# Where the ten value blocks of an attention group stand among its beats

**Profile.** The page is one execution under the profiler, slowest core; times in us unless marked ns, Lnnn a source line. Parts: engine busy times, 40 slices in busy tenths (PEclk is TensorE's granted clock), DMA queues, the critical chain, the costliest instruction groups (busy, mean ns, idle before and its releaser), DMA issues.

```text
span 791.1 us, 16084 instructions
## 1 busy us (share of the span) xinstructions
PE 720.3 (91%) x6208; PEld 473.8 (60%) x6208; DVE 535.6 (68%) x654; ACT 440.0 (56%) x798; POOL 490.7 (62%) x187
## 2 busy tenths in 40 slices
PE   3999989898898899899898889898999999999997
PEld 2886654444444444444444444444478988998897
DVE  4677986787777777777778778778126663456453
ACT  3664425677667677666667667767932332324312
POOL 2530799999999999999999999000007431243300
PEclk9999976999999999999999999999999999999999
DMA  8999974417526526615724734700153334322300
GB/s 235 332 337 375 368 238 62 77 49 121 77 56 114 85 60 102 121 32 93 123 39 86 122 49 76 121 30 29 35 174 114 95 108 136 115 73 83 133 27 27
DMA packets 69776, 93.47 MB, mean 118 GB/s; under 512 B 24304, under 2 KB 47184, under 8 KB 69712
## 3 DMA queue, kind: packets, MB, share of 16 engines
q1 hardware_dynamic: 66544, 89.46, 46.0%
q10 hardware_dynamic: 3168, 3.15, 1.4%
HBM read 53.94 MB, written 38.01 MB: 116 GB/s over the span
## 4 chain that ended last, share of the span: by engine, by line
PE 73%; ACT 8%; DVE 7%; DMA 7%; issue 3%; POOL 1%; SPq 1%; DVEq 0%; ACTq 0%; POOLq 0%
PE ps L523 27%; PE ps L710 18%; PE ps L617 16%; ACT ering L873 8%; PE ps L603 5%; PE ps L628 5%; DVE mx L992 5%; DMA xin<-in_L_attn_x 2%; DMA qk_parts<-parts 1%; DMA context<-ctx_sb 1%; DMA per_sum<-one_over_sums 1%; DMA w_raw<-in_L_attn_Wo 1%; PE ps L534 0%; PE ps L696 0%; PE ps L785 0%
## 5 line engine op out<-in xcount | busy, mean ns | idle before, releaser
L992 DVE TENSOR_REDUCE mx<-ps 128x2 f32<-128x1024 f32 (+2 forms) x320 | 350.8, 1116 | 99.6 <-PE ps L603 54.3
L873 ACT ACTIVATE ering<-ps 128x512 f32<-128x512 f32 x576 | 306.9, 613 | 144.0 <-PE ps L603 111.0
L617 PE MATMUL ps<-kst,qst 48*128 48x512 f32 (+3 forms) x768 | 235.2, 409 | 47.2 <-ACT ering L873 30.3
L1151 POOL TENSOR_SCALAR lut_tmp<-idx,lut_b 128x1408 f32<-128x1408 int32 (+1 forms) x45 | 232.5, 5168 | 4.6
L617 PEld LDWEIGHTS ps<-kst,qst 48*128 48x128 f32 x768 | 113.4, 189 | 186.1 <-DVE mx L992 67.8
L628 PE MATMUL ps<-qst,kst 50*128 50x512 f32 (+3 forms) x768 | 222.7, 394 | 0.8 <-ACT ering L873 0.8
L710 PE MATMUL ps<-ering,vg 128*32 128x512 f32 (+3 forms) x1536 | 163.4, 513 | 1.0 <-ACT ctx_sb L879 0.5
L1153 POOL TENSOR_TENSOR wf<-wf,lut_tmp 128x1408 f32<-128x1408 f32 (+1 forms) x45 | 147.8, 3284 | 3.8
L628 PEld LDWEIGHTS ps<-qst,kst 50*128 50x128 f32 x768 | 113.0, 189 | 9.5 <-ACT ering L873 7.4
L891 ACT ACTIVATE gated<-ps 128x512 f32<-128x512 f32 (+1 forms) x48 | 28.6, 596 | 115.0 <-PE ps L523 115.0
L1047 DVE TENSOR_TENSOR hid<-ps,gated 128x512 f32<-128x512 f32 x40 | 27.7, 692 | 81.8 <-ACT gated L891 81.7
(11 more groups left out here) (88 smaller groups left out, 950.2 us busy)
## 6 DMA issues: line engine op xcount, KB each, us to landing
qk_parts<-parts SPq DMA_DIRECT2D x32, 512.0 KB, 7.9
qst<-qk_parts SPq DMA_DIRECT2D x96, 128.0 KB, 4.6
kst<-qk_parts SPq DMA_DIRECT2D x96, 128.0 KB, 6.9
context<-ctx_sb SPq DMA_DIRECT2D x16, 512.0 KB, 6.2
xn_turned<-xt SPq DMA_DIRECT2D x8, 512.0 KB, 7.9
v_rows<-v_sb SPq DMA_DIRECT2D x8, 512.0 KB, 6.7
vg<-v_rows SPq DMA_DIRECT2D x32, 128.0 KB, 6.0
xt<-xn_turned SPq DMA_DIRECT2D x8, 512.0 KB, 3.4
```

Source lines behind the costliest of these rows:

```text
L617: return nc.tensor.matmul(ps_m[i % MBANKS][:, p, o * w:(o + 1) * w], qst[r][rows, heads[o] // PAIR, qb * P:(qb + 1) * P], kst[r][rows, hea ...
L873: nc.scalar.activation(ering[:, u % ERING], unit_bank(r, g, u), ACT.Exp, scale=SCALE).then_inc(exp_done, 1)
L992: nc.vector.tensor_reduce(dst, ps_m[i % MBANKS][:, :, 0:n * w].rearrange("p e (h k) -> p e h k", k=w), AX.X, ALU.max).then_inc(reduced, 1)
L1151: then(nc.gpsimd.tensor_scalar(dst, idx[:, c0:c1], float(v), lut_b[:, v:v + 1], ALU.is_equal, ALU.mult))
```

**Timings so far.**

| what | number |
| --- | --- |
| time, median of 3 (lowest to highest) | 793.72 us (790.68 to 796.85) |
| time of the profiled execution | 792.93 us |
| its span | 791.1 us |
| TensorE busy in matmuls, share of the span | 720.3 us, 91% |
| VectorE busy | 535.6 us, 68% |
| ScalarE busy | 440.0 us, 56% |
| value matmuls (line 710) of all groups, first and last start | 126.3 and 575.6 us |
| exponentials (line 873), count and mean | 576, 613 ns |
| reductions of the maxima (line 992), count and mean | 320, 1116 ns |
| chain that ended last | TensorE 73%, ScalarE 8%, VectorE 7%, DMA 7% |

**Reference program.**

```python
xn = _layernorm(x)                                   # x is (4, 1024, 256)
q, k, v = ((xn @ W).reshape(4, 1024, 16, 16) for W in (Wq, Wk, Wv))
scores = jnp.einsum('bqhd,bkhd->bhqk', q, k)
scores = jnp.where(causal, scores, -jnp.inf)
attn = jax.nn.softmax(scores / np.sqrt(16), axis=-1)
ctx = jnp.einsum('bhqk,bkhd->bqhd', attn, v).reshape(4, 1024, 256)
h = silu(xn @ lut[gate_idx].T) * (xn @ lut[up_idx].T)
return x + ctx @ Wo + bo + h @ lut[down_idx].T
```

**Change tried.** Only the list of places is changed. A group's blocks 0 and 1 both stand after beat 8, blocks 3 and 4 after beat 13, blocks 5 and 6 after beat 16; block 2 stands after beat 10, block 7 after beat 18. Blocks 8 and 9 stay where they were, after beats 1 and 3 of the next group. The place at which ScalarE copies the lower half of the context out of PSUM is worked out from the list and goes from before the group's exponential 18 to before exponential 20.

```diff
-VALUE_BEAT = [6, 8, 9, 12, 13, 15, 17, 19, 21, 23]
+VALUE_BEAT = [8, 8, 10, 13, 13, 16, 16, 18, 21, 23]
```

**After the run.** The edit cost 2.7% of the run time.

The changed kernel takes 814.20 us (median of 4, 812.90 to 815.40), the kernel before 793.74 us (median of 4, 790.68 to 796.85). The ratio is 1.0272, with a 95% interval of 1.0243 to 1.0301: 20.5 us slower. The profiled execution of the changed kernel took 812.9 us, its span is 811.1 us, 20.0 us longer than that of before.

The account below looks back on a forecast made before the run. In the second stage TensorE was taken to have the most work, with waits for exponentials and reductions on its path. Added waits of 20 us less 8 us saved made about 10 us slower: 803 us, 790 to 815.

Parts of the forecast that it names:

- What is removed: Second stage, TensorE: a value block that joins another saves 0.17 us, 3 x 16 x 0.17 = 8 us.
- The step that failed: Second stage, TensorE: products priced at about 1.0 us a beat, 1.03 us a 512-column block, 0.60 us a 256-column block.
- What is added: Second stage waits: 0.35 to 0.45 us per added beat-to-beat place, 0.15 for block 7; 1.3 us a group, 20 us.
- The strongest way to the other side: Second stage: double runs let both engines drain fully, added beat-to-beat places cost next to nothing, 8 us are kept, 786 us.

**Why the time came out as it did, and what the prediction had of it.**

The main cause: the change leaves TensorE in every group a string of five beats (4 to 8) with no value block between them. There TensorE waits for VectorE's reductions (0.72, 0.21 and 0.17 us), and in 13 of the 16 groups its granted clock then falls to the 1.2 GHz level for 3.4 us. The run of blocks 0 and 1, which stands just there, takes 2.94 us in place of 1.89, and the beat before it 1.23 in place of 0.92. That is 1.36 us in each of these groups, in 13 groups 18 us of the 20.5. Shown by three runs: moving block 0 alone, which makes the string, took 814.2 us, as much as the whole change; the change with block 0 put back took 789.0 us; and the change with redundant matmuls in the 0.72 us wait took 799.0 us, 15.2 us faster, with the clock at 1.00 from 200 to 560 us. The redundant matmuls cost 2.2 us by themselves in the kernel before; with these, the fall comes to about 17.4 us, close to the 18.

The Trainium skill, page "TensorE: Matmul & The Clock Gate", section "Part 1: The HAM clock gate", says that a hardware block gates the array's clock by how busy TensorE has been lately, down to half the rate; the run with the redundant matmuls agrees (1.00 with them, 0.50 without). By the rule of its section "Terms" (time at the low clock times what is missing of the clock) a stretch of 3.4 us at 0.50 is estimated at 1.7 us; the 1.36 us that the traces show, in the run and the beat before it, are below that.

Point by point:

- Direction: forecast slower, at 803 us, 790 to 815; measured slower, 814.2 us, twice the loss that was forecast (20.5 against about 10 us) and at the upper edge of the range. That the range held it is in part luck. With the clock held up, with the redundant matmuls in both kernels, the change costs 3.5 us: what the forecast priced came out at a third of its 10 us, and what it did not price is most of the loss.
- What is removed: the prediction took 0.17 us for each block that joins another, from a 512-column block followed after 1.03 us and a 256-column block after 0.60. Right: the joined runs at the full clock took 1.46 us in place of 1.63 and 1.89 in place of 2.06, and the third, in the run with the clock held up, 1.89. In the 13 groups of the changed kernel with a fall the third join saved nothing, since it ran at the half clock.
- The step that failed: the prediction took the products' own time as unchanged. It priced beats and blocks by rows of a stage whose clock was 1.00 (a beat at about 1.0 us of products, a block at 1.03 us), counted waits as lost time only, and put at nothing, without a reason, that the waits would also slow the matmuls behind them. The runs show that this is the loss: TensorE stands still for 3.0 us of a group before and after the change, and is busy for 27.71 us of it in place of 26.06; at the half clock the run of blocks 0 and 1 and the beat before it lose 1.36 us in each of 13 groups, 18 us in all.
- What is added, a term of the wrong size: the prediction charged 0.35 to 0.45 us of waits for each of three added places where a beat follows a beat, and 0.15 us for block 7, 1.3 us a group. It took the average wait of the ten places there were, and raised it for longer strings. The runs show that it depends on which string. With two of the three joins kept and block 0 put back, beats 9 to 13 take 0.2 us a group more than before and beats 14 to 19 with 0 and 1 of the next group the same as before (8.31 against 8.29 us), so the strings of two and three are nearly free, and a group is 0.1 us shorter than before. Only the string of five costs what was charged for one place, 0.43 us with the clock held up; VectorE, at 1.16 us a reduction, runs without a gap in it. Together that is about 0.6 us a group, half of the 1.3 (a group takes about 29.05 us where the prediction reckoned with 28, which changes little).
- The strongest way to the other side, that the engines drain in the double runs and the 8 us are kept, at 786 us, is close to what the change with block 0 put back does: 789.0 us. But of the 4.3 us that this is under the kernel before only some 2 are the groups' own: beats 9 to 13 took back 0.2 of the 0.34 us that the two joins saved in a group.

What stays open: one group of the changed kernel had the string, the same three waits and TensorE as little busy (2.40 of 3.5 us against 2.41), and its clock stayed at 1.00; why it fell in the 13 groups after it and not there, no run shows. That group took 29.29 us, 0.24 us more than one of the kernel before, which in 15 groups would be about the 3.5 us that the change costs with the clock held up; that these are the waits of the long string was not tried alone, and TensorE's idle time does not show it (3.01 us in that group, 2.98 in one before). Nor was it tried how little extra work would hold the clock.

**What to carry to other kernels.**

When work that fills TensorE's waits is gathered in fewer places, look at the stretch that is left without it: price the waits there by the engine that feeds it, and ask whether TensorE stays busy enough to keep its clock. A busy time of TensorE that grows with the same instructions, while the other engines' stays, is the sign of a lower clock, also where the page's slices show nothing but nines; cut windows of a few us to find it. Fillers that keep an engine at work may be worth their place just because they follow a wait.

**What was not expected of the hardware.**

TensorE's clock fell although no single wait of the engine was longer than 0.72 us: it had been busy for 2.41 of the 3.5 us before. That share alone does not settle it, as the group without a fall shows 2.40. In the kernel before, the same wait of 0.72 us with a value block soon behind it never brought a fall (the clock is 1.00 from 134 us to the end of the stage), and redundant matmuls in that wait prevented it in the changed kernel. The falls come in 13 groups in a row, at the same place each time, from 188 us on, 30.7 us apart; the group before them had the same waits and no fall. Each lasts about 3.4 us, though in the group shown TensorE is busy without a gap for the whole of it.
